# Causal attention in visits of two pairs of heads, with the scores two visits ahead

## The diff under test

A visit is now two pairs (four heads), and a batch has four visits. The scores have four PSUM banks, one for each head of a visit, and `sc`, `prob`, the maxima and the sums are eight heads deep. TensorE's visit `v` is: scores of visit `v + 2`, values of visit `v`, up to three projection pieces, two transposed heads of visit `v + 1`, the fourth piece, the other two transposed heads. The values of a visit's two pairs share one bank, and the odd projection pieces use that bank as well, once ScalarE has copied the values. The twelve pieces lie in the first three visits, and the output projection lies in the last visit of its own batch, in the free quarters of two score banks. ScalarE's visit is: the fourth exponential left over from visit `v + 1`, the values' copy (512 columns), a piece, two exponentials of visit `v + 2`, a transposed copy, a piece, the third exponential, the other transposed copy.

```diff
--- before.py
+++ after.py
@@ -631,7 +631,8 @@
 
     nc = c["nc"]
     scale = -1.0 / float(np.sqrt(CH))
-    DEPTH = 4
+    VISIT, DEPTH = 4, 8
+    VISITS = NH // VISIT
...
-        pt = sb("pt", [P, 4, P + SEQ])
+        pt = sb("pt", [P, VISIT, P + SEQ])
         ot = sb("ot", [P, NC, SEQ])
         fresh, summed, added, add, measure, close = updater(c, ctx, "c_")
-        ps_s, ps_t, ps_o, ring = c["psum"][:, 0:2], c["psum"][:, 2:4], c["psum"][:, 4:6], c["psum"][:, 6:8]
-        ps_xt, ps_y = ring[:, 0, 0:SEQ], ps_o[:, 1, SEQ:2 * SEQ]
-        piece_bank = lambda i: ring[:, (i + 1) % 2]
+        ps_s, ps_t, ps_o, ring = c["psum"][:, 0:4], c["psum"][:, 4:6], c["psum"][:, 6], c["psum"][:, 7]
+        ps_xt, ps_y = ring[:, 0:SEQ], ps_s[:, 0:TPB, P + SEQ:]
+        piece_bank = lambda i: ps_o if i % 2 else ring
...
-        AT_PAIR = ((), (0, 1), (2, 3), (4, 5), (6, 7), (8, 9), (10,), (11,))
+        AT_VISIT = ((0, 1, 2, 3), (4, 5, 6, 7), (8, 9, 10, 11), ())
+
+        def visit_after(n, v, by):
+            return (n, v + by) if v + by < VISITS else (n + 1, v + by - VISITS)
...
             each_pair(pool, c["batches"], batch)
+            for s in range(VISIT):
+                divide(c["batches"], s)
 
...
-            def copy_out(n, pr):
-                act.wait_ge(av_done, n * NC + pr + 1)
-                if pr == 0 and later(n):
+                if s >= VISIT or later(n):
+                    act.wait_ge(av_done, n * VISITS + s // VISIT)
+                nc.scalar.activation(pt[:, s % VISIT, :], ps_t[:, s % 2, 0:P + SEQ], ACT.Copy).then_inc(co_done, 1)
+
+            def copy_out(n, v):
+                act.wait_ge(av_done, n * VISITS + v + 1)
+                if v == 0 and later(n):
                     act.wait_ge(y_ps, n)
-                nc.scalar.activation(ot[:, pr, :], ps_o[:, pr % 2, 0:SEQ], ACT.Copy).then_inc(o_done, 1)
+                nc.scalar.activation(ot[:, 2 * v:2 * v + 2, :].rearrange("p c t -> p (c t)"), ps_o, ACT.Copy).then_inc(o_done, 1)
 
             copy_xt(0)
             for i in range(0, NPIECE, 2):
                 piece(0, 0, i)
-            exps(0, 0)
-            exps(0, 1)
+            copy_xt(1)
+            for s in range(2 * VISIT - 1):
+                exps(0, s)
+            copy_pt(0, 1)
+            copy_pt(0, 3)
 
             def batch(n, u):
-                for pr in range(NC):
-                    if pr >= 1:
-                        copy_out(n, pr - 1)
-                    elif later(n):
-                        copy_out(n - 1, NC - 1)
-                    exps(n, 2 * pr + 2) if pr + 1 < NC else exps(n + 1, 0)
-                    copy_pt(n, 2 * pr + 1)
-                    if pr == 0:
-                        copy_xt(n + 1)
-                    exps(n, 2 * pr + 3) if pr + 1 < NC else exps(n + 1, 1)
-                    for i in AT_PAIR[pr]:
-                        if i % 2 == 0:
-                            piece(n + 1, 1 - u, i)
+                for v in range(VISITS):
+                    (far, fv), (near, nv) = visit_after(n, v, 2), visit_after(n, v, 1)
+                    even = [i for i in AT_VISIT[v] if i % 2 == 0]
+                    exps(near, VISIT * nv + 3)
+                    copy_out(n, v)
+                    for i in even[:1]:
+                        piece(n + 1, 1 - u, i)
+                    if v == 3:
+                        copy_xt(n + 2)
+                    exps(far, VISIT * fv)
+                    exps(far, VISIT * fv + 1)
+                    copy_pt(near, VISIT * nv + 1)
+                    for i in even[1:]:
+                        piece(n + 1, 1 - u, i)
+                    exps(far, VISIT * fv + 2)
+                    copy_pt(near, VISIT * nv + 3)
 
             each_pair(act, c["batches"], batch)
-            copy_out(c["batches"] - 1, NC - 1)
...
-                if s >= 4 or later(n):
-                    dve.wait_ge(av_done, n * NC + s // 2 - 1)
-                nc.vector.tensor_copy(pt[:, s % 4, :], ps_t[:, s % 2, 0:P + SEQ]).then_inc(ce_done, 1)
+                if s >= VISIT or later(n):
+                    dve.wait_ge(av_done, n * VISITS + s // VISIT)
+                nc.vector.tensor_copy(pt[:, s % VISIT, :], ps_t[:, s % 2, 0:P + SEQ]).then_inc(ce_done, 1)
...
-            maxima(0, 0)
-            maxima(0, 1)
-            invert(0, 0)
-            invert(0, 1)
+            for s in range(VISIT):
+                maxima(0, s)
+            for s in range(VISIT):
+                invert(0, s)
+            for s in range(VISIT, 2 * VISIT):
+                maxima(0, s)
+            for s in range(VISIT, 2 * VISIT - 1):
+                invert(0, s)
+            copy_pt(0, 0)
+            copy_pt(0, 2)
 
             def batch(n, u):
                 step, settle, steps = chain(dve, dve_chain, (n - 1) * 2)
-                for pr in range(NC):
-                    following = [(n, 2 * pr + 2), (n, 2 * pr + 3)] if pr + 1 < NC else [(n + 1, 0), (n + 1, 1)]
-                    maxima(*following[0])
-                    copy_pt(n, 2 * pr)
-                    maxima(*following[1])
-                    if pr == 1 and later(n):
-                        add_result(n - 1)
-                    invert(*following[0])
-                    for i in AT_PAIR[pr]:
-                        if i % 2:
-                            piece(n + 1, 1 - u, i)
-                    if pr in (2, 3, 4) and later(n):
-                        dve.wait_ge(summed, n)
-                        measure(dve, n - 1, step, settle, pr - 2)
-                    if pr == 6:
+                for v in range(VISITS):
+                    (far, fv), (near, nv) = visit_after(n, v, 2), visit_after(n, v, 1)
+                    odd = [i for i in AT_VISIT[v] if i % 2]
+                    maxima(far, VISIT * fv)
+                    invert(near, VISIT * nv + 3)
+                    for s in range(1, VISIT):
+                        maxima(far, VISIT * fv + s)
+                    for i in odd[:1]:
+                        piece(n + 1, 1 - u, i)
+                    invert(far, VISIT * fv)
+                    copy_pt(near, VISIT * nv)
+                    invert(far, VISIT * fv + 1)
+                    for i in odd[1:]:
+                        piece(n + 1, 1 - u, i)
+                    if v == 3:
+                        add_result(n)
+                    copy_pt(near, VISIT * nv + 2)
+                    invert(far, VISIT * fv + 2)
+                    if v < 3 and later(n):
+                        if v == 0:
+                            dve.wait_ge(summed, n)
+                        measure(dve, n - 1, step, settle, v)
+                    if v == 1:
                         norm(n + 2)
-                    invert(*following[1])
 
             each_pair(dve, c["batches"], batch)
             last = c["batches"] - 1
             step, settle, steps = chain(dve, dve_chain, last * 2)
-            add_result(last)
             dve.wait_ge(summed, last + 1)
...
-            def scores(n, u, pr):
-                if pr == 0:
-                    pe.wait_ge(act_pieces, HALF * n + 4)
-                    pe.wait_ge(dve_pieces, HALF * n + 4)
-                if pr or later(n):
-                    pe.wait_ge(m_done, n * NH + 2 * pr)
-                for t, span in reversed(SPAN):
-                    for j in range(2):
-                        rows = slice(j * CH, (j + 1) * CH)
-                        ins = nc.tensor.matmul(ps_s[:, j, span], q[rows, u, pr, t * P:(t + 1) * P], k[rows, u, pr, 0:(t + 1) * P],
-                                               start=True, stop=True, tile_position=(j * CH, 0))
+            def scores(n, u, v):
+                pe.wait_ge(act_pieces, HALF * n + v + 1)
+                pe.wait_ge(dve_pieces, HALF * n + v + 1)
+                if v or later(n):
+                    pe.wait_ge(m_done, n * NH + VISIT * v)
+                for pair in range(2):
+                    pr = 2 * v + pair
+                    for t, span in reversed(SPAN):
+                        for j in range(2):
+                            rows = slice(j * CH, (j + 1) * CH)
+                            ins = nc.tensor.matmul(ps_s[:, 2 * pair + j, span], q[rows, u, pr, t * P:(t + 1) * P],
+                                                   k[rows, u, pr, 0:(t + 1) * P], start=True, stop=True, tile_position=(j * CH, 0))
                 ins.then_inc(s_ready, 1)
 
             def transpose_p(n, s):
...
-            def values(n, u, ch):
-                pe.wait_ge(ce_done, n * NC + ch + 1)
-                pe.wait_ge(co_done, n * NC + ch + 1)
-                if ch == 0:
+            def values(n, u, v):
+                pe.wait_ge(ce_done, n * NC + 2 * v + 2)
+                pe.wait_ge(co_done, n * NC + 2 * v + 2)
+                if v == 0:
                     pe.wait_ge(act_pieces, HALF * (n + 1))
                     pe.wait_ge(dve_pieces, HALF * (n + 1))
-                if ch >= 2 or later(n):
-                    pe.wait_ge(o_done, n * NC + ch - 1)
```

(97 more changed lines are left out.)

## The computation

```python
x = x + _L1_attn_b_ref(_layernorm(x, axis=-1), L1_attn_b_w_qkv, L1_attn_b_w_out)

def _L1_attn_b_ref(x, w_qkv, w_out):
    D_MODEL, N_HEADS, D_HEAD = (128, 16, 64)
    scale = D_HEAD ** (-0.5)
    qkv = jnp.einsum('btd,ed->bte', x, w_qkv)
    q, k, v = jnp.split(qkv, 3, axis=-1)
    q, k, v = (heads(q), heads(k), heads(v))      # (B, 16, 256, 64)
    att = jnp.einsum('bhqd,bhkd->bhqk', q, k) * scale
    causal = jnp.tril(jnp.ones((Tx, Tx), dtype=bool))
    att = jnp.where(causal, att, -jnp.inf)
    att = jax.nn.softmax(att, axis=-1)
    y = jnp.einsum('bhqk,bhkd->bhqd', att, v)
    y = y.transpose(0, 2, 1, 3).reshape(Bx, Tx, N_HEADS * D_HEAD)
    return jnp.einsum('bte,de->btd', y, w_out)
```

## Baseline

| what | value |
|---|---|
| median of three runs | 4223.6 us |
| the profiled execution: own time | 4225.55 us |
| the profiled execution: span | 4223.7 us |
| TensorE, VectorE, ScalarE, GpSimd busy, share of span | 91%, 68%, 57%, 31% |
| mean granted TensorE clock | 0.978 |
| first and last score product of the stage (L883) | 2796.6 and 3939.2 us |

### One profiled run, no edit

One profiled execution on the slowest core, in us unless ns is written; L12 is line 12 of the kernel. 1 busy time (PEld: TensorE's weight loads), 2 busy tenths in 40 slices (PEclk: granted clock), 3 DMA queues, 4 the chain that ended last, 5 costly groups with the idle time before them and its releaser, 6 DMA issues. The chain is left out here.

```text
span 4223.7 us, 109527 instructions
## 1 busy us (share of the span) xinstructions
PE 3851.0 (91%) x33888; PEld 2817.7 (67%) x33904; DVE 2877.3 (68%) x10735; ACT 2410.2 (57%) x6593; POOL 1294.6 (31%) x1697
## 2 busy tenths in 40 slices
PE   4999997989987999999999988889999999999887
PEld 3666665767765788888888864457777676776543
DVE  6999997668865555555555549966556555656698
ACT  4999997422233555555555542246666666666422
POOL 2222222333333333333333331123333333333211
PEclk9999998989998999999999999999999999999999
DMA  5444443000000122222222210000000000000000
GB/s 107 41 40 38 38 40 37 0 8 0 0 3 13 24 23 24 23 23 23 23 23 23 23 24 0 0 22 1 0 1 0 1 0 1 0 1 1 14 18 17
DMA packets 137031, 74.00 MB, mean 18 GB/s; under 512 B 10896, under 2 KB 135216, under 8 KB 136368
## 3 DMA queue, kind: packets, MB, share of 16 engines
q1 hardware_dynamic: 136880, 72.44, 13.9%
HBM read 14.74 MB, written 4.19 MB: 4 GB/s over the span
## 5 line engine op out<-in xcount | busy, mean ns | idle before, releaser
L681 POOL TENSOR_SCALAR c_prob<-c_prob,c_share 128x128 f32<-128x128 f32 (+1 forms) x1024 | 423.9, 425 | 763.3 <-DVE c_share L798 763.2
L1942 ACT ACTIVATE r_prob<-banks,r_nmax 128x256 f32<-128x256 f32 x1028 | 407.0, 477 | 406.0 <-DVE r_nmax L2028 351.4
L2028 DVE TENSOR_REDUCE r_nmax<-banks 128x2 f32<-128x512 f32 x514 | 331.0, 685 | 415.0 <-PE banks L2157 415.0
L2149 PE MATMUL banks<-r_kt,r_spread 128*128 128x256 f32 x2064 | 491.3, 381 | 14.4 <-DMA r_stack<-r_parts 14.4
L724 ACT ACTIVATE c_prob<-c_sc,c_nmax 128x128 f32<-128x128 f32 (+1 forms) x1028 | 456.3, 446 | 47.1 <-DVE c_nmax L788 46.1
L379 ACT ACTIVATE a_prob<-a_sc,a_nmax 128x256 f32<-128x256 f32 x1026 | 450.8, 505 | 45.7 <-DVE a_nmax L451 42.1
L451 DVE CUSTOM_DVE_ANT_0 a_sc<-banks,a_bias 128x256 f32<-128x256 f32 x1028 | 387.8, 417 | 66.9 <-PE banks L551 54.8
L788 DVE CUSTOM_DVE_ANT_0 c_sc<-banks,c_mask 128x128 f32<-128x128 f32 (+1 forms) x1028 | 323.6, 352 | 139.7 <-PE banks L883 67.6
L2149 PEld LDWEIGHTS banks<-r_kt,r_spread 128*128 128x128 f32 x2064 | 374.3, 191 | 55.6 <-issue 15.1
L561 PE MATMUL banks<-ident,a_prob 128*128 128x128 f32 x2048 | 315.0, 277 | 28.1 <-ACT a_pt L388 18.1
L1154 DVE SCALAR_TENSOR_TENSOR g_fresh<-banks,g_weight,g_fresh 128x128 f32<-128x128 f32 x1024 | 311.6, 341 | 4.8 <-PE banks L1035 0.9
(11 more groups left out here) (287 smaller groups left out, 8215.4 us busy)
## 6 DMA issues: line engine op xcount, KB each, us to landing
a_stack<-a_parts SPq DMA_DIRECT2D x408, 64.0 KB
r_stack<-r_parts SPq DMA_DIRECT2D x408, 64.0 KB
x_stream<-in_x SPq DMA_DIRECT2D x8, 512.0 KB, 7.3
a_bias<-in_a_bias SPq DMA_DIRECT2D x4, 1024.0 KB, 8.6
out<-x_stream SPq DMA_DIRECT2D x16, 256.0 KB, 2.3
g_w<-in_g_w SPq DMA_DIRECT2D x2, 512.0 KB
f_w<-in_f_w SPq DMA_DIRECT2D x4, 128.0 KB
g_w_in<-in_g_in SPq DMA_DIRECT2D x2, 256.0 KB
```

The source lines that it names most:

```text
L681: ins = nc.gpsimd.tensor_scalar(prob[:, at, span], prob[:, at, span], 0.0, share[:, at, t:t + 1], ALU.add, ALU.mult)
L1942: ins = nc.scalar.activation(prob[:, s % 4, i, :], ps_s[:, s % 4, i * SEQ:(i + 1) * SEQ], ACT.Exp, bias=nmax[:, s % 4, i:i + 1], scale=-1.0)
L2028: nc.vector.tensor_reduce(nmax[:, s % 4, :], ps_s[:, s % 4].rearrange("p (i k) -> p i k", i=2), AX.X, ALU.min).then_inc(m_done, 1)
L2149: nc.tensor.matmul(ps_s[:, s % 4, i * SEQ:(i + 1) * SEQ], spread[:, u, q0:q0 + UQ].rearrange("p q h t -> p (q h t)"), kt[:, u, :], start=i ...
```

## On the chip

The edit saved 1.8% of the run time.

The changed kernel takes 4147.31 us (median; 4146.18 to 4148.94) against 4224.02 us before: a ratio of 0.9818, 95% interval [0.9806, 0.983], 76.7 us less. The other stages are unchanged: from the start to 2760 us TensorE is busy for 2484.54 us, against 2485.29 us before.

What follows compares the result with a forecast made beforehand. TensorE, busy 561.32 of 572.00 us in attention's steady stretch, sets the pace, part of it hand-over. Removing both waits gains 115 us, 30 is given back: 4223.6 - 115 + 30, about 4139 us, range 4105 to 4190.

Steps and rivals of the forecast that it cites:

- the wait for the row maxima: Causal attention, ahead of the scores: TensorE's weight loads wait 30.9 us of 572 for row maxima; this should go.
- the longer groups: TensorE's score and value products run twice as long; "issue" gaps of 33.3 and 21.9 us might shrink somewhat, left out.
- the wait for GpSimd's scaled probabilities: Causal attention, ahead of the transposes: TensorE's weight loads wait 26.6 us of 572 for scaled probabilities; this should go.
- a small bonus: Possible shrinking of TensorE's "issue" gaps, 33.3 and 21.9 us, as score and value groups run twice as long; not counted.
- what is given back: Output projection waiting for four maxima 13 us, VectorE's addition and ScalarE's value copy 10 us, deeper prologue about 7 us.
- The deeper start of the pipeline: The attention stage's deeper prologue costs about 7 us, counted among the costs.
- The way to a slower kernel: ScalarE's fixed order: TensorE waits 1.2 us in each of 128 visits, 154 us against 115 gained; chance of slower 0.07.

## Looking back

### Why the prediction held in sum and missed in two of its terms

The kernel became 76.7 us faster (4224.02 to 4147.31 us); forecast were 85 us, to 4139 us. The direction, the stage and the size were right, but two terms of the sum were wrong: some 53 us too much for the wait for the row maxima, and 44 us for the longer groups left out. That they nearly cancel is luck.

**The main cause is the longer groups: 44 us net of the 85 us that the steady part gained.** The wait for GpSimd's scaled probabilities, gone too, is as large before deductions (50 us), but the same groups of transposes gave about 23 us back. TensorE now takes the scores of two pairs in one run of 16 matmul instructions, and their values in the next. From start to start a double group of scores takes 1.508 us where two single ones took 1.704, and a double group of values 1.452 us where two took 1.602. That is 0.35 us in each of 128 visits, 44 us in all. With the scores still two visits ahead and only these groups split again, the kernel took 4202.2 us, 55 us more than the changed kernel: the 44 us, and a net 12 us because the first values, with half the work ahead of them, met the transposed copies. The cost sits at the edges of the groups and not in the semaphore waits: four satisfied waits more per visit inside the long groups changed nothing (4147.6 us). Scores use the array as 64 rows by 128 columns (`64*128` in the profile), values as 128 by 64, and everything else as 128 by 128. The edge from transposes into scores shows as well: six transposes take 0.748 us ahead of scores and 0.655 us ahead of a projection piece. The Trainium skill, page "TensorEngine Tiling (Array Packing)", section "Key Properties", says "Mode switching requires drain"; the trace is consistent with that, at 0.20 us for a group of scores saved and 0.15 us for a group of values saved. No run here separates such a drain from weight loads that might start later at the edge.

**Missed: the longer groups.** The forecast saw only that "issue" gaps might shrink with them and left that out as "a small bonus". The rows that it quoted, 0.85 and 0.80 us from one group's start to the next, held the fixed part already. A pair of scores inside a long group adds 1.508 - 0.852 = 0.656 us, so 0.196 us of each single group is its edge. The largest net term of the gain was set to zero. The third figure quoted there, 0.61 us for the transposes of a pair, ends at the start of a weight load; to the next matmul, as for the other two, it is 0.72 us.

**Missed: the wait for the row maxima, 30.9 us in 572 us taken as lost, 62 us over the stage.** That row is idle time of the weight loads, and those overlap the matmuls: much of it passes while the matmuls ahead still run, or it is the edge of a group under another name. TensorE lost time to the maxima mainly in one place of the old kernel, behind the output projection, where the projection group was 3.94 us from start to start instead of 3.67. With VectorE's order in the old kernel changed so that both maxima of a pair came ahead of the transposed copy, the row fell from 30.9 to 0.4 us, and the time by only 8.8 us.

**Held: the wait for GpSimd's scaled probabilities, 26.6 us in 572 us, 53 us over the stage.** Transposes took 0.907 us a pair where 0.712 were needed, 50 us in all. A pair of the kernel before whose transposes did not wait, and the next one, whose transposes did:

```profile
3307.97 0.87 PE L892 MATMUL banks<-ident,c_prob 128*128 128x128 f32 x6
3308.69 1.03 PE L867 MATMUL banks<-c_xt,c_wq 128*128 128x256 f32 x4
...
3312.16 1.24 PE L892 MATMUL banks<-ident,c_prob 128*128 128x128 f32 x6
3313.24 1.03 PE L867 MATMUL banks<-c_xt,c_wq 128*128 128x256 f32 x4
```

With the scaling cut to a third of its columns (the rest of the probabilities left unscaled) the old kernel was 41 us faster, with transposes of 0.712 us, and the changed kernel with the same cut (4147.25 us) did not gain at all: the new lookahead hides that link completely.

**Nearly held: what is given back.** The forecast had 13 us for the output projection, which waits for the maxima because its result lies in the score banks, and 10 us together for VectorE's addition, which the next scores wait for, and for ScalarE's copy of the values, which the second projection piece waits for; both were estimates without a row behind them. The first two waits show in the fourth visit of a batch. Its two groups of transposes take 1.06 to 1.31 us ahead of the projection and 0.81 to 1.10 us behind it, instead of 0.66 and 0.75: 17 us and 7 us over the stage by their means (1.181 and 0.956 us), together about 0.73 us a batch. The third is small: the piece just behind the values takes 0.97 us, where the same piece behind transposes took 0.87 us in the old kernel, and part of these 0.10 us can be the edge of the values. The timeline of such a visit in the changed kernel:

```profile
3299.95 0.82 PE L916 MATMUL banks<-ident,c_prob 128*128 128x128 f32 x6
3301.02 3.84 PE L945 MATMUL banks<-c_wo,c_ot 128*128 128x128 f32 x32 [0.25 <-DVE c_nmax L799]
3304.69 0.82 PE L916 MATMUL banks<-ident,c_prob 128*128 128x128 f32 x6
3305.51 1.58 PE L907 MATMUL banks<-c_k,c_q 64*128 64x256 f32 x16
```

The deeper start of the pipeline was put at 7 us and measures 7.7 (from the first scores to the first group of the loop 11.9 us, before 4.2).

**The way to a slower kernel did not come.** It was that ScalarE's fixed order makes TensorE wait 1.2 us in each visit, for about 4263 us. ScalarE is idle for 102.8 us of 572 just ahead of the values' copy, and the second piece of a visit, which waits for that copy, starts 0.97 us after the first, where the third starts 0.87 us after the second: 0.1 us, not 1.2. The row of waits of the changed kernel (total us, times, longest us):

```profile
ACT c_ot L744 <- PE banks L936: 102.8, 69, 1.9
```

With the terms as measured, the sum closes: transposes 28 (50 less what the fourth visit gives back), scores 25, values 19, projection 9, pieces and the rest 3, together 85 us, less 8 us for the start, against 77 us.

### What to carry to other kernels

On an engine that looks 98% busy, measure from the start of one group to the start of the next, compare the same group in different surroundings, and take the cheapest as its need; the sum of those excesses is what reordering can win. When matmuls that use different parts of the array alternate, put those of one shape together; here each single group of eight fp32 instructions that was merged into its neighbour saved 0.15 to 0.2 us. Idle time of weight loads is a place to look and not a price, since it overlaps the matmuls; test it with the smallest edit that moves the awaited instruction before it goes into a sum.

### What the runs showed of the hardware that was not expected

A short run of fp32 matmuls that use only part of the array is dear at its edges: eight instructions of scores took 0.852 us and sixteen took 1.508, eight of values 0.801 and sixteen 1.452. Six transposes, which use the whole array, take 0.655 us ahead of other work of that shape and 0.748 us ahead of scores. Waits on semaphores that are already satisfied cost TensorE nothing that can be seen, with four more in each of 128 visits (4147.6 against 4147.3 us). TensorE's busy share was blind to the change: 561.32 us of 572 before and 562.98 after, with 8% more instructions. The Trainium skill, page "Perfetto Trace Analysis", section "Identifying the Most-Contended Engine", advises to judge TensorE by its share of the peak arithmetic rate and by the busy share of its weight loads instead; for the weight loads the traces agree, their busy time rose from 401.28 to 438.88 us of 572, or 9%.

In the kernel before, VectorE sits idle for about 3 us once in every two batches, which is once in each turn of the loop, and the profile names no releaser. Its timeline there:

```profile
3227.55 0.29 DVE L788 CUSTOM_DVE_ANT_0 c_sc<-banks,c_mask 128x128 f32<-128x128 f32 x1 [3.08 <-issue]
```

It is in those batches that the maxima came late for TensorE (the projection group 4.05 to 4.38 us, against 3.67 in the others). The gap is not the whole cause: with both maxima of a pair taken ahead of the transposed copy it is still there (3.06 to 3.34 us), and the projection group takes 3.67 to 3.79 us. The changed kernel has such a gap too, 2.63 to 2.79 us, and no group of TensorE outside the fourth visit is longer for it. What VectorE does in it was not tested.
